# Routing weights of thirteen expert duos read back from a table in memory; down products two duos behind to the end; another order on VectorE and ScalarE

### What does this kernel compute?

```python
shared = jnp.dot(jax.nn.silu(jnp.dot(h, shared_gate_w.T)) * jnp.dot(h, shared_up_w.T), shared_down_w.T)
shared = jax.nn.sigmoid(jnp.dot(h, shared_expert_gate_w.T)) * shared
probs = jax.nn.softmax(jnp.dot(h, router_w.T), axis=-1)
top_vals, top_idx = lax.top_k(probs, 8)
top_vals = top_vals / jnp.sum(top_vals, axis=-1, keepdims=True)
comb = jnp.zeros((T, 64)).at[jnp.arange(T)[:, None], top_idx].add(top_vals)
def body(acc, xs):                      # one expert; INNER = 64
    wgu, wd, w_e = xs
    g, u = jnp.split(jnp.dot(h, wgu.T), 2, axis=-1)
    return (acc + jnp.dot(jax.nn.silu(g) * u, wd.T) * w_e[:, None], None)
expert_out, _ = lax.scan(body, jnp.zeros_like(h), (gate_up_proj, down_proj, comb.T))
return x + expert_out + shared
```

### What does the change do?

- `share(d)` stays for duos 0, 1, 2 and for the shared expert, 16; the latter now writes to `up_ps[0]`. For duos 3 to 15 it is gone.
- A new matmul, `table`, leaves the weights of all 64 experts (64 x 256) in a bank; ScalarE copies it to memory on the core, a DMA writes it to a tensor in the chip's main memory (64 KB), and ten DMAs (two to a batch of up to three duos) read its rows back, each to 64 partitions, 256 KB for a duo. They stand in the queue of the weight loads. Batches 0 and 1 are asked for after the load of duo 9, batch 2 after that of duo 13, the others after the last load.
- `weigh` reads weights of duos 3 to 15 from the core's memory and writes to the bank as before.
- Down products are two duos behind to the end, not one.
- VectorE: `weigh` of an earlier duo stands ahead of `product`, `down_low` last. ScalarE: the high part of an earlier duo's `inner` ahead of `down_high`.
- GpSimd widens 12 rows in one go and not 64 in four.

```diff
 TWO_PARTS = {j: i for i, j in enumerate([j for j in JOBS if j[0] in ("rows1", "rows2", "rows3", "v", "fold")])}
 
-LAG, LAST_LAG, LAG_FALLS = 3, 1, 5
+LAG, LAST_LAG, LAG_FALLS = 3, 2, 5
+TURNED_DUOS = 3
+BATCHES = [range(3, 6), range(6, 9), range(9, 12), range(12, 15), range(15, 16)]
+BATCH_OF = {d: k for k, batch in enumerate(BATCHES) for d in batch}
+SHARE_SLOTS = 6
+FIRST_SLOT = [0, 3, 0, 3, 0]
+LOADS_BEFORE_TABLE, LOADS_BEFORE_READS, LOADS_BEFORE_THIRD = 9, 10, 14
 AHEAD = 2
 GU_RING, DN_RING, ACT_RING, PAIRED = 4, 4, 4, 2
 
...
-    s["rows_of"] = again(b).sb("rows_of", [P, E, INNER], F32R)
+    shares = again(b)
+    s["rows_of"], s["shares"] = shares.sb("rows_of", [P, 4 * TURNED_DUOS, INNER], F32R), shares.sb("shares", [P, SHARE_SLOTS, 2, TOK])
...
+                    sp.wait_ge(sem["table_taken"], 1)
+                    sp.dma_start(a["weight_table"], s["table"][:]).then_inc(sem["table_written"], 16)
+
+                def read_shares(k):
+
+                    if k == 0:
+                        sp.wait_ge(sem["table_written"], 16)
+                    if k >= 2:
+                        sp.wait_ge(sem["weighed"], BATCHES[k - 2][-1] + 1)
+                    first, last = BATCHES[k][0], BATCHES[k][-1] + 1
+                    for h in range(2):
+                        rows = a["weight_table"].rearrange("(d j h) t -> h d j t", j=2, h=2)[h, first:last]
+                        sp.dma_start(s["shares"][h * INNER:(h + 1) * INNER, FIRST_SLOT[k]:FIRST_SLOT[k] + last - first], rows.partition_broadcast(INNER)).then_inc(shares_in[k % 2], 16)
+
+                for d in range(LOADS_BEFORE_TABLE):
                     duo(d)
+                write_table()
+                for d in range(LOADS_BEFORE_TABLE, LOADS_BEFORE_READS):
+                    duo(d)
+                read_shares(0), read_shares(1)
+                for d in range(LOADS_BEFORE_READS, LOADS_BEFORE_THIRD):
+                    duo(d)
+                read_shares(2)
+                for d in range(LOADS_BEFORE_THIRD, DUOS + 1):
+                    duo(d)
+                read_shares(3), read_shares(4)
...
-                def spread_rows(k):
-
-                    if k == 0:
-                        pool.wait_ge(sem["pick_ready"], 1)
-                        pool.wait_ge(sem["item_done"], LAST_KEY + 1)
-                    some = slice(k * E // 4, (k + 1) * E // 4)
-                    nc.gpsimd.tensor_copy(s["rows_of"][:, some, :], f32(s["pick"][:, some]).unsqueeze(2).to_broadcast([P, E // 4, INNER])
-                                          ).then_inc(sem["rows_ready"], 1)
+                def spread_rows():
+
+                    pool.wait_ge(sem["pick_ready"], 1)
+                    pool.wait_ge(sem["item_done"], LAST_KEY + 1)
+                    some = 4 * TURNED_DUOS
+                    nc.gpsimd.tensor_copy(s["rows_of"][:], f32(s["pick"][:, 0:some]).unsqueeze(2).to_broadcast([P, some, INNER])).then_inc(sem["rows_ready"], 1)
 
                 def shared_low():
                     pool.wait_ge(sem["gu_hi"], DUOS + 1)
...
+
+                def table_out():
+
+                    act.wait_ge(sem["table_done"], 1)
+                    nc.scalar.activation(s["table"][:], misc_ps[0:E, 0:TOK], ACT.Copy).then_inc(sem["table_taken"], 1)
 
                 def silu(d):
                     act.wait_ge(sem["gates_done"], d + 1)
...
+                weights_out(1), table_out(), down_high(2), down_high(3), silu(1), silu(2), gate_up_high(4), inner_high(0)
 
                 for i in range(LAG, DUOS - 1):
                     silu(i)
                     if i + AHEAD <= DUOS:
                         gate_up_high(i + AHEAD)
                     for m in due(i + 1):
-                        if m == due(i + 1)[0]:
-                            down_high(i + 1)
-                        inner_high(m)
-                silu(DUOS - 1), silu(DUOS), inner_high(DUOS - 1)
+                        if m < i:
+                            inner_high(m)
+                    down_high(i + 1)
+                    if i in due(i + 1):
+                        inner_high(i)
+                silu(DUOS - 1), inner_high(DUOS - 2), silu(DUOS), inner_high(DUOS - 1)
 
             @block.vector
             def _(dve):
...
                     dve.wait_ge(sem["act_ready"], d + 1)
-                    dve.wait_ge(sem["share_ready"], d + 1)
+                    if d in BATCH_OF:
+                        k = BATCH_OF[d]
+                        dve.wait_ge(shares_in[k % 2], 32 * (k // 2 + 1))
+                        dve.wait_ge(sem["inner_lo"], d - 1)
+                        nc.vector.tensor_tensor(share_ps[d % 2][:], s["act"][:, d % ACT_RING, :],
+                                                s["shares"][:, FIRST_SLOT[k] + d - BATCHES[k][0]].rearrange("p j t -> p (j t)"), ALU.mult).then_inc(sem["weighed"], 1)
+                        return
+                    dve.wait_ge(sem["share_ready"], d + 1 if d < TURNED_DUOS else TURNED_DUOS + 1)
                     if d < DUOS:
                         nc.vector.tensor_tensor(share_ps[d % 2][:], s["act"][:, d % ACT_RING, :], share_ps[d % 2][:], ALU.mult).then_inc(sem["weighed"], 1)
                     else:
                         x = s["act"][0:INNER, d % ACT_RING, 0:TOK]
-                        nc.vector.tensor_tensor(x, x, share_ps[d % 2][0:INNER, 0:TOK], ALU.mult).then_inc(sem["weighed"], 1)
+                        nc.vector.tensor_tensor(x, x, up_ps[0][0:INNER, 0:TOK], ALU.mult).then_inc(sem["weighed"], 1)
 
                 def inner_low(d):
                     dve.wait_ge(sem["inner_hi"], d + 1)
...
 
                 for i in range(LAG, DUOS - 1):
+                    for m in due(i + 1):
+                        if m < i:
+                            weigh(m)
                     product(i)
+                    if i in due(i + 1):
+                        weigh(i)
                     for m in due(i + 1):
-                        weigh(m)
-                        if m == due(i + 1)[0]:
-                            down_low(i + 1)
                         inner_low(m)
-                product(DUOS - 1), weigh(DUOS - 1), product(DUOS), weigh(DUOS), inner_low(DUOS - 1)
+                    down_low(i + 1)
+                weigh(DUOS - 2), product(DUOS - 1), inner_low(DUOS - 2), weigh(DUOS - 1), product(DUOS), weigh(DUOS), inner_low(DUOS - 1)
                 for b in range(SEQS):
                     dve.wait_ge(sem["down_done"], DUOS + 1 + b)
                     nc.vector.tensor_tensor(s["X"][:, b, :], sum_ps[b][:, 0:D], s["X"][:, b, :], ALU.add).then_inc(sem["out_ready"], 1)
...
                         pe.wait_ge(sem["combT_ready"], SEQS)
-                        pe.wait_ge(sem["rows_ready"], 4)
+                        pe.wait_ge(sem["rows_ready"], 1)
                         pe.wait_ge(sem["job_lo"], len(TWO_PARTS))
                     elif d == 1:
                         pe.wait_ge(sem["x_added"], 2 * SEQS)
                         pe.wait_ge(sem["ln_xn"], LAST_NORM + 1)
+                    elif d < DUOS:
+                        pe.wait_ge(sem["inner_lo"], d - 1)
                     else:
-                        pe.wait_ge(sem["inner_lo"], d - 1)
+                        pe.wait_ge(sem["act_ready"], DUOS - 1)
                     for j in range(2):
                         if d < DUOS:
                             first = 4 * d + 2 * j
                             mm = nc.tensor.matmul(share_ps[d % 2][:, pair_of(j)], s["rows_of"][:, first:first + 2, :].rearrange("p e i -> p (e i)"), s["combT"][:],
                                                   start=True, stop=True, skip_group_check=True)
                         else:
-                            mm = nc.tensor.matmul(share_ps[d % 2][0:INNER, j * P:(j + 1) * P], s["gate_w"][:, j, :].to_broadcast([P, INNER]), s["ident"][:],
+                            mm = nc.tensor.matmul(up_ps[0][0:INNER, j * P:(j + 1) * P], s["gate_w"][:, j, :].to_broadcast([P, INNER]), s["ident"][:],
                                                   start=True, stop=True, skip_group_check=True)
                     mm.then_inc(sem["share_ready"], 1)
+
+                def table():
+
+                    pe.wait_ge(sem["combT_ready"], SEQS)
+                    pe.wait_ge(sem["pick_ready"], 1)
+                    pe.wait_ge(sem["lg_copied"], SEQS)
+                    nc.tensor.matmul(misc_ps[0:E, 0:TOK], s["pick"][:], s["combT"][:], start=True, stop=True, skip_group_check=True).then_inc(sem["table_done"], 1)
 
                 def down(d):
                     if d < DUOS:
...
                         pe.wait_ge(sem["oT_lo"], PIECES)
-                        pe.wait_ge(sem["combT_ready"], SEQS)
+                        pe.wait_ge(sem["table_taken"], 1)
                     last = d == DUOS - 1
    ...
                 keep_clock(10, s_ps[1]), turn_rows("rows3", 1), ups_begin(), logits(1), ups_end(), gates(0), gates(1), turn_weights(1), ups(1)
-                share(0), gates(2), ups(2)
```

(28 more changed lines are left out.)

### Where does the old version spend its time?

How to read it: one execution, slowest core, us unless ns; L and a number is a source line. 1 busy time by engine, 2 the same in 40 slices (tenths; PEclk the granted TensorE clock), 3 DMA queues, 4 the chain that set the end, 5 groups by cost and what they waited for, 6 DMA issues and landing times.

```text
span 209.5 us, 4120 instructions; the slowest of 8 cores (208.9 to 209.6 us)
## 1 busy us (share of the span) xinstructions
PE 199.6 (95%) x1477; PEld 184.4 (88%) x1477; DVE 149.0 (71%) x293; ACT 134.8 (64%) x312; POOL 108.7 (52%) x99
## 2 busy tenths in 40 slices
PE   2999989999998999999999998999999999999995
PEld 1799779988996988788889998999999999999993
DVE  2227599999998775878878776758767675566652
ACT  2278686978789656699988744665636546655430
POOL 1174250684195186664685635567445545577400
PEclk9999999999999999999999999999999999999999
DMA  4999976852500000830005499515744531000001
GB/s 106 279 353 307 335 254 158 274 154 75 153 1 0 3 0 11 188 119 0 3 3 150 116 276 331 181 28 194 234 157 148 176 126 52 0 3 0 5 0 50
DMA packets 7492, 26.20 MB, mean 125 GB/s; under 512 B 1072, under 2 KB 1968, under 8 KB 7472
## 3 DMA queue, kind: packets, MB, share of 16 engines
q1 hardware_dynamic: 7184, 25.83, 39.8%
q10 hardware_dynamic: 288, 0.11, 0.2%
HBM read 25.67 MB, written 0.26 MB: 124 GB/s over the span
## 4 chain that ended last, share of the span: by engine, by line
PE 81%; DVE 11%; ACT 3%; DMA 2%; issue 1%; POOL 0%; DVEq 0%; ACTq 0%
PE bank L111 20%; PE bank L113 19%; PE bank L112 19%; PE bank L998 5%; PE bank L1082 3%; PE bank L1012 3%; PE bank L917 2%; PE bank L1161 2%; PE bank L1196 2%; ACT s_probs L515 2%; DMA s_X<-x 2%; PE bank L971 1%; DVE s_woL L651 1%; DVE s_sums L710 1%; PE bank L1201 1%
## 5 line engine op out<-in xcount | busy, mean ns | idle before, releaser
L424 POOL TENSOR_TENSOR s_probs<-s_probs,s_rinv 128x512 f32<-128x512 f32 (+1 forms) x17 | 16.8, 990 | 24.8 <-DVE s_rinv L684 24.8
L766 DVE TENSOR_TENSOR s_act<-bank,s_silu 128x512 f32<-128x512 f32 x16 | 11.0, 688 | 15.5 <-PE bank L113 15.5
L430 POOL TENSOR_TENSOR s_item_rstd<-s_item_var,s_neghalf 128x4 f32<-128x4 f32 x16 | 16.1, 1009 | 11.0 <-DVE s_item_var L712 10.6
L111 PE MATMUL bank<-s_wdnH,s_innerL 128*128 128x256 f32 x64 | 18.2, 284 | 0.0
L112 PE MATMUL bank<-s_wdnL,s_innerH 128*128 128x256 f32 x64 | 18.1, 283 | 0.0
L113 PE MATMUL bank<-s_wdnH,s_innerH 128*128 128x256 f32 x64 | 18.1, 283 | 0.0
L578 ACT ACTIVATE s_silu<-bank 128x512 f32<-128x512 f32 x16 | 9.6, 597 | 12.4 <-PE bank L113 12.4
L759 DVE TENSOR_TENSOR s_wdnL<-s_raw,s_wdnH 128x512 fp32r<-128x512 f32 x16 | 15.7, 982 | 2.5 <-ACT s_wdnH L561 2.4
L585 ACT ACTIVATE s_innerH<-bank 128x512 fp32r<-128x512 f32 x16 | 9.5, 596 | 11.2 <-DVE bank L776 11.2
L440 POOL TENSOR_TENSOR s_wgu3L<-s_raw,s_wgu3H 128x512 fp32r<-128x512 f32 x8 | 11.2, 1425 | 8.6 <-ACT s_wgu3H L554 8.6
L440 POOL TENSOR_TENSOR s_wgu0L<-s_raw,s_wgu0H 128x512 fp32r<-128x512 f32 x8 | 11.1, 1408 | 7.2 <-ACT s_wgu0H L554 7.2
(11 more groups left out here) (247 smaller groups left out, 780.6 us busy)
## 6 DMA issues: line engine op xcount, KB each, us to landing
s_raw<-experts SPq DMA_DIRECT2D x16, 768.0 KB, 5.5
s_stage<-attn SPq DMA_DIRECT2D x17, 512.0 KB, 9.5
s_stage<-fold SPq DMA_DIRECT2D x8, 384.0 KB, 3.7
s_X<-x SPq DMA_DIRECT2D x1, 256.0 KB, 3.3
s_stage<-ctx SPq DMA_DIRECT2D x1, 256.0 KB, 6.1
s_raw<-shared SPq DMA_DIRECT2D x1, 256.0 KB, 2.7
out<-s_X SPq DMA_DIRECT2D x2, 128.0 KB, 1.7
s_router<-router SPq DMA_DIRECT2D x1, 66.0 KB, 2.3
```

The costliest lines, as they stand in the source:

```text
L111: nc.tensor.matmul(out, ll, rh, start=start, stop=False, skip_group_check=True)
L424: nc.gpsimd.tensor_tensor(probs, probs, unit_slot("rinv", u)[:, heads_of(i)].unsqueeze(2).to_broadcast(list(probs.shape)), ALU.mult).then_ ...
L430: nc.gpsimd.tensor_tensor(item_slot("item_rstd", r), item_slot("item_var", r), s["neghalf"][:], ALU.pow).then_inc(sem["item_rstd_ready"], 1)
L766: nc.vector.tensor_tensor(s["act"][:, d % ACT_RING, :], up_ps[d % 2][:], s["silu"][:, d % PAIRED, :], ALU.mult).then_inc(sem["act_ready"], 1)
```

### What were the times without the change?

| | before |
|---|---|
| median of the timed runs | 212.5 us |
| the profiled execution: its own time / span of its slowest core | 211.76 us / 209.6 us |
| cores in it | 208.9 to 209.6 us, granted TensorE clock 0.999 to 1.0 |
| TensorE busy | 199.6 us (95%) of the span |
| VectorE, ScalarE, GpSimd busy | 149.0, 134.8, 108.7 us |
| chain that ended last | TensorE 81%, VectorE 11%, ScalarE 3%, DMA 2% |
| `share` matmuls (L1161) | 32, from 136.9 to 198.1 us; VectorE waited for them twice, 2.6 us in all |
| widening of `rows_of` on GpSimd (L449) | 4 casts of 1.04 us, at 100.91, 110.00, 116.85, 120.71 us |
| DMA | 26.20 MB, mean 125 GB/s; the last expert weights are issued by 172 us |

### What was expected?

The prediction took TensorE as the bound in the expert part: 13 x 0.24 = 3.1 us of share matmuls leave, one table matmul adds 0.12 us, so 3.0 us less, from 212.5 to 209.5 us, range 208.7 to 211.0 us.

### Did it help?

The edit saved 1.5% of the run time.

| | before | after |
|---|---|---|
| median of five timed runs | 212.35 us | 209.39 us |
| ratio, 95% interval | | 0.9852, 0.9821 to 0.9882 |
| profiled execution: own time / span | 211.76 / 209.6 us | 208.86 / 207.0 us |
| TensorE busy, instructions | 199.6 us, 1477 | 196.8 us, 1452 |
| VectorE busy | 149.0 us | 153.2 us |

The kernel is 3.0 us faster, and what it lost is 25 TensorE instructions: 26 share matmuls, and one table matmul back.

A forecast was written before the change was run, and what follows sets the result against it.

The forecast's parts named there:

- TensorE is the bound; a share pair is worth 0.24 us: Expert part: TensorE busy 10.00 of 10.00 us; dropping two share matmuls in each of thirteen duos saves 3.1 us.
- VectorE's four operations sum to 3.4 us, still under 4.2 us: VectorE in a duo: even with weighing at 0.98 us, its work of 3.4 us stays under TensorE's 4.2 us.
- VectorE is busy for 6.2 to 7.6 us of 10 and the others for less: Expert part, 150 to 160 and 180 to 190 us: VectorE busy 6.2 to 7.6 us, engines other than TensorE less.
- A duo takes TensorE 4.2 us: TensorE's time for a duo after the change: about 36 matmuls at 0.116 us each, 4.2 us.
- With down products two duos behind no result is wanted at once: Expert duos: with the larger lag, TensorE needs none of VectorE's results immediately; no separate time was given.
- The reads land as a weight load does, in 5.5 us, and duo 3 is weighed near 148 us: Table reads: a 768 KB batch lands like a 5.5 us weight load; duo 3's weighing has some 5 us to spare.
- The way to a slower end that the prediction named: Near duo 3: reads twice as long, or ScalarE's copy holding SiLUs, stall TensorE some 5 us: 214.5 us; slower 0.04.
- ScalarE's copy of the table might hold the first SiLUs: ScalarE's copy waits for the table and delays the first SiLUs; TensorE stands some 5 us near duo 3, 214.5 us.
- GpSimd's shorter widening is off the chain: GpSimd's reduced widening of rows lies off the chain of waits; no time was given for it.
- the end adds and removes nothing: End of the chain: the larger lag only moves one down product behind the last ups; TensorE runs without a gap.

### Why was the prediction right, and where its steps were not?

The main cause: TensorE has 26 share matmuls fewer (the ones that spread thirteen duos' routing weights over the partitions) and one table matmul more, at 0.12 us each, in a stretch where it is never idle. With those 26 matmuls put back into the changed kernel it took 212.74 us, as before; without them 209.39 us. The forecast of 3.0 us and 209.5 us rested on this and was met: 2.96 us and 209.39 us.

A second condition was not in it. The table makes VectorE slower, and the new order of its work keeps that from TensorE. With the table but the lag and orders of before, the kernel took 212.6 us, and TensorE stood 3.0 us for the low parts of `inner`. The saving and the cost were of one size. The number held because the change had the new order in it, and the prediction gave that order no part: this much of the hit was luck.

Point by point:

- "TensorE is the bound; a share pair is worth 0.24 us": right, shown by the matmuls put back.
- "VectorE's four operations sum to 3.4 us, still under 4.2 us": this step failed. (Its terms add up to 3.34.) The weighing was put at 0.98 us by analogy with the weights' low part, which also reads two inputs from the core's memory. It took 1.78 us where it met GpSimd's subtractions, in six of thirteen duos, since they take turns, and 0.69 us elsewhere (mean 1.20). In such a duo of the changed kernel the four come to 3.66 us from first start to last end. And a sum under TensorE's share was the wrong test. With the table, a lag of two and the orders of before, the weights' low part took 1.78 us as well, 4.26 us passed from the start of the product to the end of the low part of `inner`, against TensorE's 4.32 us, and that was already too late; before the change it was 2.78 us.
- "VectorE is busy for 6.2 to 7.6 us of 10 and the others for less": misread for the second stretch, where GpSimd was busy for 7.03 us and VectorE for 6.18. GpSimd was not on the path, but its work in that stretch is what made VectorE's operations dearer.
- "A duo takes TensorE 4.2 us": mis-sized. 86 matmuls are counted in 10 us, but each is 0.28 us long in the pipe, so some lie across the edges. The chain gives 0.12 us apart, 4.32 us for 36.
- "With down products two duos behind no result is wanted at once": this credited the lag. With the table, lag two and the old orders the kernel took 211.91 us; with the new orders and a lag of one it took 209.25, 209.92 and 211.38 us, and in the first of these, the one with a profile, TensorE never waited for VectorE in the expert part. A larger lag does not help if VectorE makes the low part a duo later as well: it is then wanted as soon after its turn as before. The orders, which the prediction passed over, were what counted.
- "The reads land as a weight load does, in 5.5 us, and duo 3 is weighed near 148 us": too short. Loads landed in 9.3 us, reads of half a batch in 10.8 us, and the first weighing from the table began at 151.69 us on core 4, without a wait, and 0.5 us later on core 1, which waited that long for the read. TensorE, three duos ahead there, never noticed. The way to a slower end that the prediction named, reads twice as long, came true in its first half and cost nothing; with three of the five batches not read the kernel took 209.92 us. Whether the small rows made the reads slow was not tested.
- "ScalarE's copy of the table might hold the first SiLUs": ScalarE waited 1.4 us for the table matmul, and TensorE did not wait for the SiLUs.
- "GpSimd's shorter widening is off the chain" and "the end adds and removes nothing": right. With the shorter widening kept and the share matmuls back, nothing was gained; the shared expert's down product took 1.06 us in both.

### What carries over to other kernels?

When work is moved off the engine that is the bound, find what now feeds that engine, and lay the times out in the order of the instructions: from the last input to the result that is wanted, not as a sum of busy times. Put the operation that gives the wanted result ahead of those that can wait. When an operand moves from a bank to the core's memory, look at what GpSimd does at that moment before taking over the old duration, and look at the operation next to it as well: here the neighbour lost more (0.68 to 1.78 us) than the one that was changed (0.70 to 1.24 us).

### What did the runs show of the hardware that was not expected?

- The same VectorE multiplication of 128x512 took 0.69 us with one input in a bank, beside a busy GpSimd, and up to 1.79 us with both in the core's memory; with both there and GpSimd idle it took 0.69 us too. GpSimd paid too: 1.75 us and not 1.30 for a subtraction that met one of them. Where the two meet, they alternate, instruction by instruction.
- Reads of 1 KB rows, each sent to 64 partitions, landed in 10.8 us for 384 KB, while 768 KB of weights had landed in 5.5 us before; the weight loads that shared the queue with them went to 9.3 us. How much of this is the small rows and how much the queue was not separated.
